# Zero rows in the key stage, one source one-hot in six by ScalarE, and block ranges read as one packed number

### Which function is being tuned?

```python
x, src, dst = ...            # (1250, 512), 41250 edges sorted by dst, with self loops
xn = layernorm(x)
alpha = sum(q[dst] * k[src]) / sqrt(512)
ex = exp(alpha - segment_max(alpha, dst)[dst])
agg = segment_sum(ex / segment_sum(ex, dst)[dst] * v[src], dst)
# counts[n, c] = number of edges with dst n and src c   (what the counting stage makes)
x = x + gnn(xn, agg) + mix(xn)          # mix: softmax over keys, context = k^T v, out = q context
x = x + moe(layernorm(x))               # tokens scattered into 32 x 98 slots, empty slots are zero
```

### What was edited?

Three things are changed. (1) The tile of zero rows and its three stores to the device memory go from the counting stage to the key stage, where SyncE issues them ahead of the move of the block ranges and waits for them at the end. (2) Of the six source one-hots of two blocks, the last is made by ScalarE as relu(1 - |side_no - col|) in two dependent passes; ScalarE now runs the same loop as the other engines, and takes the bank of a range after the first pair of blocks of the next one. TensorE waits for that one-hot on a semaphore of its own. (3) First and last block of a range are packed into one integer, last x 128 + first, which each engine loads once and takes apart with a mask and a shift.

```diff
+SHIFT = 128
...
-        self.col = b.sb("g_col", [TOK, STEPS + SUB])
-        self.code = b.sb("g_code", [TOK, STEPS + SUB], F16)
+        self.col = b.sb("g_col", [TOK, SUB * (SHIFT + SETS)])
+        self.code = b.sb("g_code", [TOK, SUB * (SHIFT + SETS)], F16)
         self.side_no = b.sb("g_side_no", [TOK, SIDE], F16)
-        self.span_row = b.sb("g_span_row", [1, 2 * NW], I32)
+        self.span_row = b.sb("g_span_row", [1, NW], I32)
...
-        dve.tensor_copy(self.span_int[:, :], self.span[:, :]).then_inc(self.span_ready, 1)
+        dve.scalar_tensor_tensor(self.span_int[:, :], self.span[:, 1:2], float(SHIFT), self.span[:, 0:1], ALU.mult, ALU.add
+                                 ).then_inc(self.span_ready, 1)
 
     def move_spans(self, sp):
         sp.wait_ge(self.span_ready, 1)
-        sp.dma_start(self.span_row[0:1, :].rearrange("o (t k) -> o t k", k=2), self.span_int[:, :]
+        sp.dma_start(self.span_row[0:1, :].rearrange("o (t k) -> o t k", k=1), self.span_int[:, :]
                      ).then_inc(self.span_loaded, 16)
...
-        zero_rows = b.sb("c_zero_rows", [CAP, ROW])
+        apart = b.sb("c_apart", [TOK, SIDE], F16)
...
         hot_used = b.sem("c_hot_used")
+        apart_ready = b.sem("c_apart_ready")
+        act_hot_ready = b.sem("c_act_hot_ready")
...
         def span(engine, w):
-            first = engine.value_load(edges.span_row[0:1, 2 * w:2 * w + 1], min_val=0, max_val=NEB - 2 * SETS)
-            stop = engine.value_load(edges.span_row[0:1, 2 * w + 1:2 * w + 2], min_val=2 * SETS, max_val=NEB)
-            return first, stop
-
-        def windows(engine, start, block, end):
+            both = engine.value_load(edges.span_row[0:1, w:w + 1], min_val=2 * SETS * SHIFT, max_val=NEB * SHIFT + NEB - 2 * SETS)
+            return both & (SHIFT - 1), both >> 7
+
+        def windows(engine, start, block, end, between=lambda w: None):
 
 
             first, stop = span(engine, 0)
@@ -508,6 +510,7 @@
                 now, until = first + SETS, stop
                 if w + 1 < NW:
                     first, stop = span(engine, w + 1)
+                between(w)
                 with engine.Fori(now, until, SETS) as r:
                     for ring in range(SETS):
                         block(w, r + ring, ring, False)
@@ -516,25 +519,16 @@
         @block.sync
         def _(sp):
             fold_inputs.load_first(sp)
-            sp.wait_ge(consts, 3)
-            sp.dma_start(slots_in[0:SLOTS, :].rearrange("(e p) c -> p e c", p=CAP),
-                         zero_rows[:, :].unsqueeze(1).to_broadcast([CAP, EXPERTS, ROW])).then_inc(cleared, 16)
-            sp.dma_start(acc_rows[N:N + CAP, :], zero_rows[:, 0:D]).then_inc(cleared, 16)
-            sp.dma_start(acc_odd.rearrange("(r p) c -> p r c", p=CAP),
-                         zero_rows[:, 0:D].unsqueeze(1).to_broadcast([CAP, ODD_ROWS // CAP, D])).then_inc(cleared, 16)
             flat = counts.rearrange("n (s c) -> (n s) c", s=SIDES)
...
-            sp.wait_ge(cleared, 48)
...
-            pool.memset(zero_rows[:, 0:D + 1], 0.0).then_inc(consts, 1)
-            pool.iota(zero_rows[:, D + 1:ROW].bitcast(I32), [[1, 1]], base=N, channel_multiplier=1).then_inc(consts, 1)
...
                 dve.wait_ge(hot_used, serial)
                 codes = edges.code[:, bass.ds(r * SUB, SUB)].unsqueeze(1).to_broadcast([TOK, P, SUB])
                 dve.tensor_tensor(dst_hot[:, ring, :, :], edges.dst_no[:, w, :, :], codes, ALU.is_equal)
-                for k in range(SUB):
+                for k in range(SUB - 1 if ring == SETS - 1 else SUB):
                     dve.tensor_scalar(src_hot[:, ring, k, :], edges.side_no[:, :], edges.col[:, bass.ds(r * SUB + k, 1)], None,
                                       ALU.is_equal).then_inc(hot_ready, 1)
                 dve.reg_add(serial, serial, SUB)
@@ -555,7 +549,26 @@
 
         @block.scalar
         def _(act):
-            for w in range(NW):
+            used = act.alloc_register("c_act_used")
+            act.reg_mov(used, SETS * SUB)
+            turn = act.alloc_register("c_act_turn")
+            act.reg_mov(turn, 1)
+
+            def hot(w, r, ring, opens):
+                if ring < SETS - 1:
+                    return
+                act.activation(apart[:, :], edges.side_no[:, :], ACT.Abs, bias=edges.col[:, bass.ds(r * SUB + (SUB - 1), 1)],
+                               scale=-1.0).then_inc(apart_ready, 1)
+                act.wait_ge(apart_ready, turn)
+                act.wait_ge(hot_used, used)
+                act.activation(src_hot[:, ring, SUB - 1, :], apart[:, :], ACT.Relu, bias=1.0, scale=-1.0).then_inc(act_hot_ready, 1)
+                act.wait_ge(act_hot_ready, turn)
+                act.reg_add(used, used, SETS * SUB)
+                act.reg_add(turn, turn, 1)
+
+            def take(w):
+                if w < 0:
+                    return
                 act.wait_ge(counted, w + 1)
                 if w >= 2:
                     act.wait_ge(stored[w % 2], 16 * (w // 2))
@@ -563,10 +576,15 @@
                     ins = act.activation(count_out[w % 2][:, cols], acc[w % 2][:, i, 0:cols.stop - cols.start], ACT.Copy)
                 ins.then_inc(copied, 1)
 
+            windows(act, lambda w: None, hot, lambda w: None, lambda w: take(w - 1))
+            take(NW - 1)
+
         @block.tensor
         def _(pe):
             serial = pe.alloc_register("c_pe_serial")
             pe.reg_mov(serial, 1)
+            turn = pe.alloc_register("c_pe_turn")
+            pe.reg_mov(turn, 1)
             pe.wait_ge(consts, 1)
 
             def start(w):
@@ -575,12 +593,19 @@
 
             def add(w, r, ring, opens):
                 for k in range(SUB):
-                    pe.wait_ge(hot_ready, serial)
+                    by_act = ring == SETS - 1 and k == SUB - 1
+                    if by_act:
+                        pe.wait_ge(act_hot_ready, turn)
+                    else:
+                        pe.wait_ge(hot_ready, serial)
                     for i, cols in enumerate(HALVES):
                         ins = pe.matmul(acc[w % 2][:, i, 0:cols.stop - cols.start], dst_hot[:, ring, :, k],
                                         src_hot[:, ring, k, cols], start=opens and k == 0, stop=False)
                     ins.then_inc(hot_used, 1)
-                    pe.reg_add(serial, serial, 1)
+                    if by_act:
+                        pe.reg_add(turn, turn, 1)
+                    else:
+                        pe.reg_add(serial, serial, 1)
...
+        zero_rows = b.sb("m_zero_rows", [CAP, ROW])
...
             for k in range(2):
                 pool.memset(context[k][:, :, :].bitcast(F32), 0.0).then_inc(clear, 1)
+            pool.memset(zero_rows[:, 0:D + 1], 0.0).then_inc(blank, 1)
+            pool.iota(zero_rows[:, D + 1:ROW].bitcast(I32), [[1, 1]], base=N, channel_multiplier=1).then_inc(blank, 1)
             edges.make_numbers(pool)
...
         @block.sync
         def _(sp):
+            sp.wait_ge(blank, 2)
+            sp.dma_start(slots_in[0:SLOTS, :].rearrange("(e p) c -> p e c", p=CAP),
+                         zero_rows[:, :].unsqueeze(1).to_broadcast([CAP, EXPERTS, ROW])).then_inc(cleared, 16)
+            sp.dma_start(acc_rows[N:N + CAP, :], zero_rows[:, 0:D]).then_inc(cleared, 16)
+            sp.dma_start(acc_odd.rearrange("(r p) c -> p r c", p=CAP),
+                         zero_rows[:, 0:D].unsqueeze(1).to_broadcast([CAP, ODD_ROWS // CAP, D])).then_inc(cleared, 16)
             edges.move_spans(sp)
             sp.wait_ge(edges.span_loaded, 16)
             sp.wait_ge(w_out_loaded, 16)
+            sp.wait_ge(cleared, 48)
```

More of the change, by code:

```diff
@@ L141, in open_spans @@
         self.blocks = tmp.sb("g_blocks", [NW, 2])
-        self.span_int = tmp.sb("g_span_int", [NW, 2], I32)
+        self.span_int = tmp.sb("g_span_int", [NW, 1], I32)
     def open(self, tmp):
@@ L471, in _, with stage_count @@
             turn(DC, len(units))
-def stage_count(nc, edges, counts, fold_inputs, slots_in, acc_rows, acc_odd):
+def stage_count(nc, edges, counts, fold_inputs):
     HALVES = (slice(0, 313), slice(313, SIDE))
@@ L491, in stage_count @@
         stored = [b.sem(f"c_stored{i}") for i in range(2)]
-        cleared = b.sem("c_cleared")
         block = ctx.enter_context(nc.Block())
         def span(engine, w):
-            first = engine.value_load(edges.span_row[0:1, 2 * w:2 * w + 1], min_val=0, max_val=NEB - 2 * SETS)
-            stop = engine.value_load(edges.span_row[0:1, 2 * w + 1:2 * w + 2], min_val=2 * SETS, max_val=NEB)
-            return first, stop
-        def windows(engine, start, block, end):
+            both = engine.value_load(edges.span_row[0:1, w:w + 1], min_val=2 * SETS * SHIFT, max_val=NEB * SHIFT + NEB - 2 * SETS)
+            return both & (SHIFT - 1), both >> 7
+        def windows(engine, start, block, end, between=lambda w: None):
             first, stop = span(engine, 0)
@@ L1868, in wide, with stage_mix @@
```

(8 more changed lines are left out.)

### What does the profiler show before the change?

How to read it: one execution, slowest core, us unless ns; L and a number is a source line. 1 busy time by engine, 2 the same in 40 slices (tenths; PEclk the granted TensorE clock), 3 DMA queues, 4 the chain that set the end, 5 groups by cost and what they waited for, 6 DMA issues and landing times. The chain is left out here.

```text
span 1842.1 us, 25716 instructions
## 1 busy us (share of the span) xinstructions
PE 1628.2 (88%) x8978; PEld 1340.3 (73%) x8978; DVE 1035.0 (56%) x2333; ACT 485.6 (26%) x882; POOL 188.1 (10%) x183
## 2 busy tenths in 40 slices
PE   4889668879999889999999999999999883899993
PEld 3777333337888679988889888998898773788882
DVE  7336769985554255645544554555467765455551
ACT  3122100013332021212211221122133322455551
POOL 0800000000000044410000000000100112121121
PEclk8999889988999999999999999999999986899996
DMA  5001540004442143312011210111110217799995
GB/s 154 1 0 35 208 169 18 18 18 172 171 171 92 53 125 95 100 55 88 24 42 47 70 47 30 53 49 36 40 58 27 71 61 268 248 332 329 335 315 129
DMA packets 97809, 200.39 MB, mean 109 GB/s; under 512 B 5757, under 2 KB 8573, under 8 KB 97685
## 3 DMA queue, kind: packets, MB, share of 16 engines
q1 hardware_dynamic: 75758, 150.53, 24.3%
q0 software_dynamic: 8592, 22.45, 5.1%
q10 hardware_dynamic: 13399, 26.64, 4.2%
HBM read 148.94 MB, written 55.77 MB: 111 GB/s over the span
## 5 line engine op out<-in xcount | busy, mean ns | idle before, releaser
L580 PE MATMUL c_acc<-c_src_hot,c_dst_hot 125*128 125x313 bf16 x852 | 146.7, 313 | 53.8 <-DVE c_src_hot L550 38.6
L580 PEld LDWEIGHTS c_acc<-c_src_hot,c_dst_hot 125*128 125x128 bf16 x852 | 66.2, 108 | 134.3 <-DVE c_src_hot L550 103.7
L550 DVE TENSOR_SCALAR c_src_hot<-g_side_no,g_col 125x625 bf16<-125x625 f16 x426 | 137.4, 383 | 0.0
L1583 ACT ACTIVATE a_score<-a_score,a_shift 125x1254 f32<-125x1254 f32 x40 | 53.9, 1348 | 301.6 <-DVE a_shift L1677 301.6
L2427 DVE TENSOR_TENSOR e_down_lo<-e_weights,e_down_hi 128x512 fp32r<-128x512 f32 x128 | 79.9, 687 | 81.9 <-ACT e_down_hi L2374 81.8
L2487 PEld LDWEIGHTS e_mid_bank<-e_rows_t,e_weights 128*128 128x128 f32 x1024 | 122.0, 196 | 3.7 <-ACT e_rows_t L2357 0.2
L2487 PE MATMUL e_mid_bank<-e_rows_t,e_weights 128*128 128x98 f32 x1024 | 121.6, 278 | 0.0
L1781 PE MATMUL a_bank_c<-xnT_hi,a_query_w_hi 128*128 (+1 forms) x320 | 93.6, 293 | 9.0 <-DVE a_query_w_lo L1643 9.0
L1781 PE MATMUL a_bank_c<-xnT_lo,a_query_w_hi 128*128 (+1 forms) x320 | 91.7, 287 | 0.0
L1781 PE MATMUL a_bank_c<-xnT_hi,a_query_w_lo 128*128 (+1 forms) x320 | 91.4, 285 | 0.0
L1822 PE MATMUL a_bank_a<-a_value_hi,a_prob_t_hi 125*125 125x512 f32 x200 | 81.2, 406 | 0.0
(11 more groups left out here) (401 smaller groups left out, 3865.7 us busy)
## 6 DMA issues: line engine op xcount, KB each, us to landing
e_weights<-in_L_ffn_W SPq DMA_DIRECT2D x64, 1024.0 KB, 14.0
a_count<-counts_dram SPq DMA_DIRECT2D x40, 305.2 KB
a_hold<-hidden_dram ACTq DMA_DIRECT2D x18, 500.0 KB
hidden_dram<-a_hold ACTq DMA_DIRECT2D x15, 500.0 KB
slots_in_dram<-c_zero_rows SPq DMA_DIRECT2D x1, 6296.5 KB
e_rows<-slots_in_dram SPq DMA_DIRECT2D x32, 196.8 KB
f_query_raw<-in_L_gnn_Wq SPq DMA_DIRECT2D x4, 1024.0 KB
f_key_raw<-in_L_gnn_Wk SPq DMA_DIRECT2D x4, 1024.0 KB, 8.0
```

Of the source, the lines that this page charges most:

```text
L550: dve.tensor_scalar(src_hot[:, ring, k, :], edges.side_no[:, :], edges.col[:, bass.ds(r * SUB + k, 1)], None, ALU.is_equal).then_inc(hot_r ...
L580: ins = pe.matmul(acc[w % 2][:, i, 0:cols.stop - cols.start], dst_hot[:, ring, :, k], src_hot[:, ring, k, cols], start=opens and k == 0, s ...
L1583: act.activation(score[t][:, :], score[t][:, :], ACT.Exp, bias=shift[:, t:t + 1], scale=SCALE).then_inc(exp_done, 1)
```

### What were the times without the change?

| | |
|---|---|
| median of 3 runs | 1857.82 us (1850.99 to 1858.28) |
| profiled execution, its own time | 1843.84 us |
| its span in the trace | 1842.1 us |
| mean granted TensorE clock | 0.953 of full speed |
| busy over the span: PE, DVE, ACT, POOL | 88%, 56%, 26%, 10% |
| counting: first one-hot to last matmul | 204.8 to 402.3 us |
| counting: L548 (destination one-hots) | 142 instructions, median 423 ns |
| counting: L550 (source one-hots) | 426 instructions, median 382 ns |
| counting: L580 (matmuls) | 852 instructions, median 298 ns |
| VectorE, a pair of blocks from start to start | 265.55 to 267.98 us, 2.43 us |
| granted clock in 204-250, 250-300, 300-403 us | 0.86, 0.90, 1.00 |
| DMA in 204-250 us | engines 0.92 busy, 326 GB/s |

### What happened to the run time?

Run time stayed within half a per cent, down by 0.42%.

The changed kernel takes 1843.91 us (median of 10 runs, 1840.77 to 1845.60) against 1854.55 us for the kernel before (1847.57 to 1858.28). The ratio is 0.9958, with a 95% interval of 0.9941 to 0.9974: by the ratio some 8 us faster (the medians are 10.6 us apart), where 1825 us and a gain of 33 us had been forecast. The profiled execution took 1841.22 us, its span is 1839.5 us. The profiled execution of before (1843.84 us) was shorter than each of its ten timed runs, so the two spans differ by less than the medians do; the traces are used here for where time lies, not for the total.

The account below looks back on a forecast made before the run. VectorE was taken to set the pace of counting, with TensorE following directly. The terms -21 - 15 + 2 - 1 + 2 = -33 us gave 1825 us, range 1811 to 1838 us; faster 0.94, same 0.03, slower 0.03.

Parts of the forecast that it names:

- counting (about 35 us less): Counting stage: 21 us from the one-hot and 15 us from the zeros gained, 1 us packed number gained, 2 us boundaries lost.
- the key stage (at most 2 us more): Key stage, 53 to 130 us: DMA moves 1 GB/s, so the 9.2 MB of zeros (28 us) fit; about 2 us lost.
- delay nothing by more than about 2 us: Key stage: the zero stores fit in idle DMA time, costing at most about 2 us, late instruction loads included.
- One source one-hot less in six: Counting stage: taking one of six source one-hots, about 0.3 us each, from VectorE frees 71 x 0.3 = 21 us.
- 1 us for the packed number: One register read less per range on each engine; about 1 us gained in all that shows.
- 2 us for the range boundaries: Counting stage: faster VectorE meets TensorE's pause at each of 20 range boundaries more often; 2 us lost.
- the forecast's 21 and 15 us: Counting stage: 21 us from one one-hot less on VectorE, 15 us (10.9 plus about 4) from zeros leaving its start.
- ScalarE as the new limit: Rival, counting stage: ScalarE needs over 2.7 us per pair and sets the loop; about 1870 us; slower given 0.03.
- its estimate of 1.7 us per pair: Counting stage: ScalarE's two passes with waits take some 1.7 us per pair of blocks, inside the new 2.1 us.
- Twelve matmuls in 2.15 us: Counting stage: twelve matmuls in a row take only 2.15 us against VectorE's 2.43 us, so VectorE sets the pace.
- a ScalarE of 3.0 us a pair: Rival's size, counting stage: 71 x 0.9 us = 64 us come in place of the 21 us, about 1870 us.

Follow-up runs that it names:

- with the pause: Changed kernel, but GpSimd waits once after its first ten iotas until VectorE has finished the block ranges: 1827.10 us (one run).

### Why was the prediction wrong?

**The main cause.** The gain of 33 us was forecast as a sum of counting (about 35 us less) and the key stage (at most 2 us more); some 8 us came by the ratio, 10.6 us by the medians. Counting came as forecast, 196.7 to 161.0 us, 35.7 us less. The key stage, though, became 32.5 us longer, since one VectorE instruction in it went from 0.67 to 37.74 us: a `tensor_scalar` from SBUF to SBUF that waits for GpSimd. The change put a memset and an iota (0.6 us together, for the tile of zeros) in front of GpSimd's twenty iotas; VectorE's instruction then came 0.83 us into the first iota and got through only when the last one had ended (85.48 us; it ends at 85.54 us). TensorE stood still for 30.0 us behind it, and its granted clock, 0.50 of full speed in the pause, cost some 2 us more when the work came back (an estimate: 0.50 in 94 to 96 us and 0.60 in 96 to 100 us). With GpSimd's iotas held back until VectorE had finished the block ranges, and nothing else changed, the kernel took 1807.16 us, 0.9774 of the kernel before (0.9746 to 0.9802); with that memset and iota alone added to the kernel before, it took 1886.58 us (one run) against 1850.88 us.

**The step that failed** was that the zeros, moved to the key stage, "delay nothing by more than about 2 us". It looked at one resource, the DMA engines (1 GB/s in that stretch), and there it was right: with the iotas held back, 9.2 MB ran beside the stage at about 300 GB/s and the query stage began at 133.4 us, 1.0 us later than before; moved behind the iotas, the stores left the wait at 37.75 us and the time at 1840.27 us (one run). The delay came from the part that had no term in the sum, GpSimd's 0.6 us of making the tile. The trace of before showed GpSimd busy with iotas in just this stretch (38.51 us), and VectorE's timeline showed two instructions on 110 columns at 0.67 and 1.86 us beside neighbours of the same size at 0.26 us: a contention that was there already and could grow.

**The counting stage.** One source one-hot less in six, 71 x 0.3 us = 21 us, was sized rightly: a pair of blocks takes VectorE 2.13 us where it took 2.43 us, as the timeline of the changed kernel shows. The terms of 1 us for the packed number and of 2 us for the range boundaries rested on no row and were not priced by a run; what VectorE waited for TensorE in all was 2.0 us.

```profile
276.05 0.41 DVE L542 TENSOR_TENSOR c_dst_hot<-g_dst_no,g_code 125x384 bf16<-125x384 f16 x1
...
276.38 0.96 DVE L544 TENSOR_SCALAR c_src_hot<-g_side_no,g_col 125x625 bf16<-125x625 f16 x3
...
277.25 0.42 DVE L542 TENSOR_TENSOR c_dst_hot<-g_dst_no,g_code 125x384 bf16<-125x384 f16 x1
277.59 0.67 DVE L544 TENSOR_SCALAR c_src_hot<-g_side_no,g_col 125x625 bf16<-125x625 f16 x2
...
278.18 0.42 DVE L542 TENSOR_TENSOR c_dst_hot<-g_dst_no,g_code 125x384 bf16<-125x384 f16 x1
```

It is not independent of the zeros, though. With the stores of zeros left in the counting stage, the one-hots by ScalarE and the packed ranges together gave only 9.5 us there (196.7 to 187.2 us), since ScalarE, waiting 26.0 us for a counts store, then makes no one-hots; taking the zeros away gave the other 26.2 us (187.2 to 161.0 us). These are single traces. The times of the whole kernel give 13.3 us for the first step (1850.88 to 1837.56 us, ratio 0.9926, 0.9901 to 0.9950) and 30.4 us for the second (to 1807.16 us, with the iotas held back). So the forecast's 21 and 15 us had the sum of the stage right; its split might hold with the zeros moved first, but that order was not run, nor was the packed number alone.

**ScalarE as the new limit**, the rival named in the forecast, came nearer than its estimate of 1.7 us per pair says. The cycle is 2.01 us against VectorE's 2.13 us (265.93 to 267.94 us; the waits between the two dependent passes are in it), and 2.93 us in a pair in which ScalarE also takes a bank (269.91 to 272.84 us):

```profile
265.93 0.82 ACT L560 ACTIVATE c_apart<-g_side_no,g_col 125x625 f16<-125x625 f16 x1 [0.44 <-ACT c_src_hot L564]
...
266.78 0.72 ACT L564 ACTIVATE c_src_hot<-c_apart 125x625 bf16<-125x625 f16 x1
...
267.94 0.82 ACT L560 ACTIVATE c_apart<-g_side_no,g_col 125x625 f16<-125x625 f16 x1 [0.43 <-ACT c_src_hot L564]
...
269.91 0.82 ACT L560 ACTIVATE c_apart<-g_side_no,g_col 125x625 f16<-125x625 f16 x1 [0.40 <-ACT c_src_hot L564]
...
272.84 0.82 ACT L560 ACTIVATE c_apart<-g_side_no,g_col 125x625 f16<-125x625 f16 x1
```

Over the stage that leaves ScalarE no slack. An estimate: 71 pairs of 2.01 us and 20 banks of 0.92 us come to 161 us, which is the length of the stage (161.0 us), and ScalarE waited for TensorE for only 2.6 us in all. VectorE waited 2.0 us for TensorE, so it was full too. TensorE waited 68.8 us in 203 waits for VectorE's one-hots and 11.4 us in 32 for ScalarE's. A second one-hot of the six for ScalarE would not fit, and a faster VectorE would now meet ScalarE.

Two figures of the forecast are wrong without bearing on the result. Twelve matmuls in 2.15 us were taken as TensorE's own pace; that row holds waits for VectorE, and with less waiting ten matmuls took 1.55 us:

```profile
272.76 1.55 PE L602 MATMUL c_acc<-c_src_hot,c_dst_hot 125*128 125x313 bf16 x10 [0.53 <-DVE c_src_hot L544]
```

Read as TensorE's pace, 2.15 us would have been longer than the new pair of 2.13 us. And a ScalarE of 3.0 us a pair would by the forecast's own terms have cost 64 us on top of 1825 us, so about 1889 us and not 1870 us.

**What stays open.** Why VectorE got in at the end of the first iota in two traces (request 1.98 us into it, in the kernel before, and 1.97 us with the zeros back in counting) and at no boundary between iotas in four others (0.83 us in the changed kernel, 0.82 us with the stores later, 0.83 us with GpSimd's extra work alone, 1.30 us with the pause) is not settled. The moment of the request within the first iota orders all six, but it was never varied by itself, and it is not the whole rule. In the kernel before, the next `tensor_scalar` came 0.15 us into the second iota and still got in at its end (1.86 us). Beside GpSimd's two memsets just ahead, a `tensor_scalar` that came 0.11 to 0.12 us into the first memset took 0.47 us in five of the eight traces and got in only behind the second memset, after 0.93 or 0.94 us, in the other three. For one kernel the outcome looks fixed: the ten runs of the changed kernel lie within 4.8 us and the ten of the kernel before within 10.7 us, where the other outcome would show as 32 us.

### What carries over to other kernels?

Work that moves into an idle DMA stretch brings its preparation along; ask on which engine the tile is made, and what stands behind that engine and beside it. A VectorE `tensor_scalar` from SBUF to SBUF that runs beside a long chain of GpSimd instructions can wait for the whole chain: give it another form (1809.89 us here, one run), or let GpSimd start after it, with one semaphore wait (1807.16 us), both against 1843.91 us. The trace shows such a wait as busy time of the VectorE instruction, and no list of waits names it. An instruction of a few tenths of a microsecond that shows two to seven times its neighbours' duration in the trace of before (0.67 and 1.86 us against 0.26 us) is the sign to look for. When work is handed to an engine with room, count what it does only now and then as well: here the bank copies filled ScalarE's cycle of 2.01 us up to VectorE's.

### What did the runs show of the hardware?

- VectorE's `tensor_scalar` of 20 x 110 float32, SBUF to SBUF, took 0.21 and 0.27 us with GpSimd idle, and 0.67, 1.86, 18.38 or 37.74 us beside GpSimd's iotas (2.58 us for the first of a run, 1.94 us for the others), each time ending 0.05 to 0.07 us after an iota did. `tensor_tensor`, `scalar_tensor_tensor` and `tensor_reduce` of the same size took 0.24 to 0.27 us in all these traces, and `tensor_scalar` on 20 x 1 took 0.14 us, beside the iotas too. A cast of 20 x 2 took 0.81 us beside the iotas in the kernel before, where a `scalar_tensor_tensor` of 20 x 1 in its place took 0.15 us. The Trainium skill, page "SBUF — State Buffer", section "Who interferes with whom", says that VectorE in a two-port performance mode, which copy, cast and tensor_scalar can enter, and GpSimd exclude each other through a shared pair of ports. The trace agrees on which forms wait: the scalar_tensor_tensor in the same place, beside iotas that read nothing, took 0.26 us.
- The same section has the winner hold the ports "for the whole instruction". Here VectorE was kept out over 19 boundaries between instructions (20 iotas), and over 9 where GpSimd paused after ten, while in the kernel before it got in after one. The measurement decides: the wait can be as long as GpSimd's unbroken run of instructions.
- That section also says that DMA never contends with a compute engine. The trace with the iotas held back agrees: a `tensor_scalar` of 20 x 110 took 0.27 us while the stores of zeros moved 294 GB/s (48.65 to 49.0 us).
